# Ones, cleared strips and masks ahead of x, fifteen warm-up products, 24 filler products, and a new order on all engines

**Profiler page.** How to read it: one execution, slowest core, us unless ns; L and a number is a source line. 1 busy time by engine, 2 the same in 40 slices (tenths; PEclk the granted TensorE clock), 3 DMA queues, 4 the chain that set the end, 5 groups by cost and what they waited for, 6 DMA issues and landing times.

```text
span 83.2 us, 1807 instructions; the slowest of 8 cores (80.8 to 83.2 us)
## 1 busy us (share of the span) xinstructions
PE 65.0 (78%) x625; PEld 48.0 (58%) x630; DVE 52.2 (63%) x161; ACT 41.2 (49%) x125; POOL 35.0 (42%) x67
## 2 busy tenths in 40 slices
PE   0089985626989994999999999998699789899700
PEld 0089951514766561675776665795259369699600
DVE  0344028899179798490799553488778686657560
ACT  4190039757701308259627569782484458281500
POOL 3048899000000029999990210048403333736440
PEclk9999999999555999999999999999999999999996
DMA  0868350007300046000000000000000000000112
GB/s 19 220 146 294 72 164 0 0 0 254 124 4 8 4 150 232 4 0 8 0 4 0 8 8 0 0 8 0 0 0 0 0 0 0 8 0 0 32 32 63
DMA packets 3480, 3.88 MB, mean 47 GB/s; under 512 B 464, under 2 KB 2832, under 8 KB 3472
## 3 DMA queue, kind: packets, MB, share of 16 engines
q1 hardware_dynamic: 3328, 3.64, 14.3%
q10 hardware_dynamic: 144, 0.13, 0.5%
HBM read 1.90 MB, written 0.26 MB: 26 GB/s over the span
## 4 chain that ended last, share of the span: by engine, by line
PE 48%; DVE 27%; issue 6%; POOL 6%; ACT 5%; DMA 3%; POOLq 1%; DVEq 0%; ACTq 0%
DVE a_nmax L683 9%; PE bank_d L826 7%; DMA x_in<-in_x 3%; PE bank_b L962 3%; PE bank_a L819 2%; PE bank_b L1057 2%; ACT q_exp L502 2%; PE bank_b L1009 2%; PE bank_d L935 2%; PE bank_c L875 2%; DVE q_nmax L637 2%; DVE m_nmax L730 2%; PE bank_a L856 1%; PE bank_b L916 1%; PE bank_a L1009 1%
## 5 line engine op out<-in xcount | busy, mean ns | idle before, releaser
L424 POOL TENSOR_SCALAR W_neg<-W_sb,W_nthr 128x512 f32<-128x512 f32 x2 | 4.0, 2004 | 16.2 <-DVE W_nthr L616 16.2
L826 PE MATMUL bank_d<-ones 128*128 128x128 f32 x24 | 5.5, 428 | 4.4 <-DVE ones L604 4.4
L826 PEld LDWEIGHTS bank_d<-ones 128*128 128x128 f32 x24 | 5.2, 332 | 4.4 <-DVE ones L604 4.4
L434 POOL TENSOR_SCALAR p_var<-p_mv 128x1 f32<-128x1 f32 x4 | 0.8, 191 | 14.7 <-DVE p_mv L722 14.6
L531 ACT ACTIVATE probs<-bank_d 128x512 f32<-128x512 f32 x9 | 5.6, 617 | 0.7 <-remote 0.5
L962 PE MATMUL bank_b<-probs,v_head 128*32 128x128 f32 x160 | 5.2, 275 | 0.2 <-DVE y L717 0.2
L683 DVE TENSOR_REDUCE a_nmax<-bank_c 128x2 f32<-128x512 f32 (+1 forms) x7 | 4.8, 682 | 0.5 <-PE bank_c L916 0.5
L683 DVE TENSOR_REDUCE a_nmax<-bank_b 128x2 f32<-128x512 f32 (+1 forms) x5 | 3.4, 683 | 2.4 <-PE bank_b L916 2.4
L683 DVE TENSOR_REDUCE a_nmax<-bank_a 128x2 f32<-128x512 f32 (+1 forms) x7 | 4.6, 682 | 0.4 <-remote 0.4
L962 PEld LDWEIGHTS bank_b<-probs,v_head 128*32 128x32 f32 x160 | 4.1, 109 | 0.9 <-ACT probs L531 0.6
L531 ACT ACTIVATE probs<-bank_a 128x512 f32<-128x512 f32 x5 | 3.1, 616 | 2.7 <-remote 2.7
(11 more groups left out here) (262 smaller groups left out, 223.8 us busy)
## 6 DMA issues: line engine op xcount, KB each, us to landing
strips<-kq_parts SPq DMA_DIRECT2D x6, 256.0 KB, 2.5
W_sb<-in_W SPq DMA_DIRECT2D x1, 512.0 KB, 6.1
pfV_sb<-in_pfV SPq DMA_DIRECT2D x1, 320.0 KB, 2.9
pfKT_sb<-in_pfKT SPq DMA_DIRECT2D x1, 256.0 KB, 4.9
out<-x_out SPq DMA_DIRECT2D x4, 64.0 KB, 1.6
KT_sb<-in_KT SPq DMA_DIRECT2D x1, 192.0 KB, 2.8
V_sb<-in_V SPq DMA_DIRECT2D x1, 192.0 KB, 5.2
x_in<-in_x SPq DMA_DIRECT2D x1, 128.0 KB, 2.6
```

The costliest lines, as they stand in the source:

```text
L424: nc.gpsimd.tensor_scalar(W_neg[:, i, :], W_sb[:, i, :], W_nthr[:, i:i + 1], 1.0, ALU.is_lt, ALU.mult)\
L826: mm(A.d[:, 0:P], ones[:], ones[:], start=True, stop=True)
```

**Starting point.**

- median of 3 runs: 85.78 us (85.75 to 85.91)
- profiled execution, own time: 85.12 us
- its span, slowest core: 83.2 us (cores 80.8 to 83.2)
- busy: PE, DVE, ACT, POOL: 65.0, 52.2, 41.2, 35.0 us
- x of A and B landed: 3.46 us
- DVE normalises A's two tiles: 6.06 to 6.66 us

**Reference program.**

```python
# x: (16, 256, 128) f32; pattention(x, K, V) = softmax(x K^T * 128**-0.5) V
x  = layernorm(x_in)
h  = layer_norm(x)
q, k, v = pattention(h, qK, qV), pattention(h, kK, kV), pattention(h, vK, vV)
o  = causal_sdpa(q, k, v)                  # 16 heads of 8
x1 = pattention(o, pK, pV) + x
y  = pattention(layer_norm(x1), fK, fV) + x1      # fK, fV: (512, 128)
x2 = x_in + layernorm(y)
z  = layernorm(x2)
u  = relu(z @ quantize(W1).T + b1) @ quantize(W2).T + b2  # quantize: threshold at half of mean(|W|)
out = x2 + layernorm(u)
```

**Change tried.** DVE writes the ones and A's strips before it waits for x. GpSimd makes both masks before the first inverse root, and quantises both weights in one go. SyncE loads the quantised weights W second instead of seventh, and V next to last. PE runs 15 warm-up products instead of 12, and 24 filler products of the same kind between other steps: eight into the upper part of bank d (`fill_opening`), sixteen in pairs into banks that are free at that point (`fill`). The lists of steps of all engines and the assignment of banks are laid out anew. No step of the computation is taken out.

```diff
-        WARM = 12
+        WARM = 15
@@ SyncE
             in_order([
-                (load_x, A), (load, KT_sb[:], KT, K_loaded), (load, b1_sb[:], b[:, 0:FC], b_loaded),
+                (load_x, A), (load, b1_sb[:], b[:, 0:FC], b_loaded),
+                (load, W_sb[:].rearrange("p a c -> p (a c)"), W, W_loaded), (load, KT_sb[:], KT, K_loaded),
                 (load, pfKT_sb[:, NP:NP + NF], pfKT[:, NP:NP + NF], pf_loaded),
-                (load, V_sb[:].rearrange("p a c -> p (a c)"), V, V_loaded),
-                (load, W_sb[:].rearrange("p a c -> p (a c)"), W, W_loaded), (load_pK,),
-                (load, pfV_sb[:].rearrange("p a c -> p (a c)"), pfV, pf_loaded),
-                (load, b2_sb[:], b[:, FC:FC + C], b_loaded)])
+                (load, pfV_sb[:].rearrange("p a c -> p (a c)"), pfV, pf_loaded), (load_pK,),
+                (load, V_sb[:].rearrange("p a c -> p (a c)"), V, V_loaded), (load, b2_sb[:], b[:, FC:FC + C], b_loaded)])
...
-                (stack_high, A), (stack_low, A), (move_max, A, 0), (stack_high, B), (stack_low, B), (move_max, A, 1),
+                (stack_high, A), (stack_low, A), (stack_high, B), (stack_low, B), (move_max, A, 0), (move_max, A, 1),
@@ GpSimd
-                (make_ident,), (qkv_rstd, A), (qkv_rstd, B), (x1_rstd, A), (x1_rstd, B), (make_row_mask,), (clear_v, A),
-                (clear_v, B), (make_col_mask,), (quantize, 0), (keep_x1, A, 0), (keep_x1, B, 0), (keep_x1, A, 1),
+                (make_ident,), (make_row_mask,), (make_col_mask,), (qkv_rstd, A), (qkv_rstd, B), (x1_rstd, B),
+                (clear_v, A), (clear_v, B), (quantize, 0), (quantize, 1), (keep_x1, B, 0), (keep_x1, B, 1),
+                (x1_rstd, A), (keep_x1, A, 0), (proj_rstd, A, 0), (keep_x1, A, 1), (proj_rstd, A, 1), (proj_rstd, B, 0),
...
@@ ScalarE
-                (qkv_exp, A, 1, 'q'), (qkv_exp, A, 1, 'k'), (qkv_exp, B, 0, 'q'), (qkv_exp, A, 0, 'v'),
-                (qkv_exp, B, 0, 'k'), (k_prob_T, A), (q_prob_T, A), (qkv_exp, A, 1, 'v'), (k_high, A), (q_high, A),
-                (qkv_exp, B, 1, 'q'), (qkv_exp, B, 1, 'k'), (qkv_exp, B, 0, 'v'), (qkv_exp, B, 1, 'v'), (k_prob_T, B),
-                (weight_sums,), (k_high, B), (q_prob_T, B), (max_T, A, 0), (q_high, B), (attn_exp, A, 0), (max_T, A, 1),
+                (qkv_exp, A, 1, 'q'), (qkv_exp, A, 1, 'k'), (qkv_exp, A, 0, 'v'), (qkv_exp, A, 1, 'v'),
+                (qkv_exp, B, 0, 'q'), (k_prob_T, A), (q_prob_T, A), (qkv_exp, B, 0, 'k'), (k_high, A), (q_high, A),
+                (qkv_exp, B, 1, 'q'), (qkv_exp, B, 1, 'k'), (qkv_exp, B, 0, 'v'), (qkv_exp, B, 1, 'v'), (weight_sums,),
+                (k_prob_T, B), (q_prob_T, B), (k_high, B), (q_high, B), (max_T, A, 0), (attn_exp, A, 0), (max_T, A, 1),
...
@@ VectorE
-                (qkv_stats, B), (make_ones,), (qkv_stats, A), (qkv_ln, A), (qkv_ln, B), (qkv_max, A, 0),
+                (make_ones,), (clear_strips, A), (qkv_stats, A), (qkv_stats, B), (qkv_ln, A), (qkv_ln, B),
...
-                (clear_strips, A), (v_rsum, A), (qkv_max, B, 1), (k_low, A), (qk_prob, B, 0, 'q'), (v_prob_T, A),
-                (q_low, A), (qk_rsum, B, 1), (qk_prob, B, 1, 'k'), (v_rsum, B), (v_out, A), (v_prob_T, B), (v_out, B),
-                (qk_prob, B, 1, 'q'), (k_low, B), (attn_max, A, 0), (attn_max, A, 1), (q_low, B), (weight_threshold,),
-                (attn_max, A, 2), (attn_max, B, 0), (proj_o, A, 0), (attn_max, B, 1), (proj_max, A, 0),
+                (qkv_max, B, 1), (v_rsum, A), (v_prob_T, A), (k_low, A), (qk_prob, B, 0, 'k'), (qk_rsum, B, 1),
+                (qk_prob, B, 0, 'q'), (q_low, A), (qk_prob, B, 1, 'k'), (qk_prob, B, 1, 'q'), (v_rsum, B),
+                (v_prob_T, B), (v_out, A), (v_out, B), (k_low, B), (weight_threshold,), (q_low, B), (attn_max, A, 0),
+                (attn_max, A, 1), (attn_max, A, 2), (attn_max, B, 0), (proj_o, A, 0), (attn_max, B, 1),
...
@@ TensorE
+            def fill_opening(s):
+
+                mm(s.d[:, T:T + P], ones[:], ones[:], start=True, stop=True)
+
+            def fill(name, times):
+
+                await_bank(A, name)
+                for _ in range(times):
+                    mm(bank_of(A, name)[:, 0:P], ones[:], ones[:], start=True, stop=True)
...
                 owner, name, at = user_before(s, step, g)
+                if name.startswith("fill"):
+                    return
...
-                (warm,), (qkv_ln_T, A), (qkv_ln_T, B), (qkv_logits, A, 0), (qkv_logits, A, 1), (qkv_logits, B, 0),
-                (qkv_logits, B, 1), (k_prob_T, A), (q_prob_T, A), (k, A), (q, A), (v_prob_T, A), (v, A), (k_prob_T, B),
-                (v_prob_T, B), (k, B), (v, B), (row, A, 0), (weight_sums,), (q_prob_T, B), (row, A, 1), (max_T, A, 0),
-                (q, B), (row, A, 2), (col, A, 0), (max_T, A, 1), (row, B, 0), (pv, A, 0), (col, A, 1), (att_T, A, 0),
+                (warm,), (qkv_ln_T, A), (fill_opening, A), (fill_opening, A), (qkv_ln_T, B), (qkv_logits, A, 0),
+                (qkv_logits, A, 1), (qkv_logits, B, 0), (qkv_logits, B, 1), (fill_opening, A), (fill_opening, A),
+                (fill_opening, A), (fill_opening, A), (fill_opening, A), (k_prob_T, A), (fill_opening, A),
+                (q_prob_T, A), (k, A), (q, A), (v_prob_T, A), (v, A), (fill, "fill6", 2), (v_prob_T, B), (k_prob_T, B),
+                (q_prob_T, B), (v, B), (k, B), (q, B), (weight_sums,), (row, A, 0), (row, A, 1), (fill, "fill7", 2),
+                (max_T, A, 0), (fill, "fill3", 2), (row, A, 2), (fill, "fill0", 2), (col, A, 0), (max_T, A, 1),
+                (row, B, 0), (pv, A, 0), (col, A, 1), (fill, "fill4", 2), (att_T, A, 0), (col, A, 2), (o_T, A, 0),
...
+                (mix_out, A, 1), (mix_prob_T, B, 0, 0), (z_T, A, 0), (mix_prob_T, B, 0, 1), (fill, "fill1", 2),
...
+                (up, B, 1, 1), (down, B, 0), (down, B, 1), (fill, "fill5", 2), (fill, "fill2", 2)])
```

More of the change, by code:

```diff
@@ L108, in build_block @@
         pool_prep = Track(sem("pool_prep"), ["zero_ident", "ident", "power", "zero_ident_bf", "ident_bf", "zero_row",
-                                             "row_mask", "v_zero0", "v_one0", "v_zero1", "v_one1", "zero_col",
-                                             "col_mask"])
+                                             "row_mask", "zero_col", "col_mask", "v_zero0", "v_one0", "v_zero1",
+                                             "v_one1"])
         act_prep = Track(sem("act_prep"), ["strips_k1", "strips_q1"])
@@ L257, in build_block @@
         USES = [
[L258 to L276, removed]
+                (A, "fill6", (1,)), (A, "sums", (0,)), (A, "row0", (3, 1, 5, 2)), (A, "row1", (6, 4, 0, 7)),
@@ new lines, in build_block @@
+                (A, "fill7", (3,)), (A, "max_T0", (1,)), (A, "fill3", (5,)), (A, "row2", (3, 2, 5, 1)),
+                (A, "fill0", (6,)), (A, "col0", (4, 0, 7, 6)), (A, "max_T1", (3,)), (B, "row0", (2, 5, 1, 4)),
+                (A, "out0", (0,)), (A, "col1", (7, 6, 3, 2)), (A, "fill4", (5,)), (A, "att_T:0", (1,)),
+                (A, "col2", (0, 4, 5, 7)), (A, "o_T:0", (6,)), (B, "row1", (1, 3, 2, 0)), (B, "max_T0", (4,)),
+                (A, "out1", (5,)), (B, "row2", (7, 4, 6, 1)), (A, "logits:0", (3,)), (B, "col0", (2, 0, 3, 7)),
@@ new lines, in build_block @@
+                (A, "prob_T:0", (5,)), (A, "att_T:1", (4,)), (B, "max_T1", (6,)), (A, "out:0", (2,)),
+                (A, "o_T:1", (1,)), (B, "out0", (5,)), (A, "logits:1", (0,)), (B, "att_T:0", (4,)), (A, "ln_T:0", (3,)),
+                (B, "col1", (7, 6, 1, 2)), (B, "o_T:0", (5,)), (A, "mix_logits:0", (0,)), (B, "logits:0", (3,)),
+                (B, "col2", (4, 5, 7, 6)), (A, "prob_T:1", (1,)), (A, "mix_prob_T0:0", (2,)),
+                (A, "mix_prob_T1:0", (0,)), (B, "prob_T:0", (3,)), (A, "out:1", (1,)), (A, "mix_out:0", (2,)),
@@ new lines, in build_block @@
+                (B, "out:0", (3,)), (B, "out1", (0,)), (A, "ln_T:1", (4,)), (B, "ln_T:0", (1,)), (B, "att_T:1", (5,)),
+                (A, "mix_logits:1", (7,)), (B, "o_T:1", (6,)), (B, "logits:1", (3,)), (B, "mix_logits:0", (0,)),
+                (B, "prob_T:1", (4,)), (A, "mix_prob_T0:1", (2,)), (A, "mix_prob_T1:1", (5,)), (B, "out:1", (6,)),
+                (A, "mix_out:1", (1,)), (B, "mix_prob_T0:0", (7,)), (A, "z_T:0", (3,)), (B, "mix_prob_T1:0", (4,)),
+                (A, "fill1", (2,)), (B, "ln_T:1", (5,)), (A, "up01:0", (0,)), (B, "mix_logits:1", (6,)),
@@ new lines, in build_block @@
+                (B, "mix_out:0", (3,)), (A, "up23:0", (1,)), (B, "mix_prob_T0:1", (7,)), (B, "mix_prob_T1:1", (2,)),
+                (A, "z_T:1", (4,)), (B, "mix_out:1", (5,)), (A, "up01:1", (6,)), (A, "down:0", (3,)),
+                (B, "z_T:0", (7,)), (A, "up23:1", (2,)), (B, "up01:0", (4,)), (A, "down:1", (0,)), (B, "z_T:1", (1,)),
+                (B, "up23:0", (5,)), (B, "up01:1", (7,)), (B, "up23:1", (6,)), (B, "down:0", (2,)), (B, "down:1", (3,)),
+                (A, "fill5", (1,)), (A, "fill2", (4,))]
@@ L465, in _ @@
             in_order([
```

(83 more changed lines are left out.)

**After the run.** New time over old: 0.924, so faster.

The kernel takes 79.28 us (median of 4 runs, 79.14 to 79.36) against 85.77 us for the kernel before (85.65 to 85.91): a ratio of 0.924, 95% interval 0.9217 to 0.9264. The profiled execution took 79.36 us; before it took 85.12 us, 0.65 us less than its median, so the two traces (spans 77.5 and 83.2 us) show 5.7 of the 6.5 us.

The account below looks back on a forecast made before the run. It took PE's late warm-up and DVE's strip writes on the chain, then half clock on the slowest core, to set the end: 85.78 - 4.0 - 1.0 + 0.9 = 81.7 us, range 80.0 to 83.6 us.

Parts of the forecast that it names:

- the two moves ahead of x: Opening: warm-up started early saves 2.1 us, A's strips written in the wait for x 1.9 us; together 4.0 us at most.
- the clock: About 6 us of half clock on the slowest core; if fillers keep the clock up, 1.0 us saved.
- 0.9 us given back by the new order and the fillers: Second sequence's work and weight sums ahead of A's rows, plus fillers inside PE's busy stretch: about 0.9 us lost.
- the stretch of the attention maxima: Twelve DVE maxima in a row, four taking 2.40 us, set the pace; no gain from the new order counted there.
- the tail: New order of the last forty microseconds, PE nearly always busy: neutral within a microsecond.
- the early warm-up: Opening on PE: fifteen products from near 0.9 us, 0.46 us each, end near 7.8 instead of 9.87 us; 2.1 us saved.
- A's strips: Two DVE strip writes, 0.91 us each, leave the chain at 15.84 to 17.83 us for the wait for x; 1.9 us saved.
- The strongest way to slower: Late V, masks holding GpSimd's first inverse root, fillers and worse tail: about 86.5 us; slower by over 0.2% has chance 0.04.

**Why the prediction had the direction right and the size wrong.**

I predicted 81.7 us, as 85.78 less 4.0 us for the two moves ahead of x, less 1.0 us for the clock, plus 0.9 us given back by the new order and the fillers. Measured: 79.28 us, outside the range of 80.0 to 83.6 us. The steps that failed are the 1.0 us for the clock, which was 1.6 us, and the nothing that I put on the stretch of the attention maxima and on the tail, which gained 0.6 and 0.5 us by the new order alone.

The cause of the gain is threefold. Between the slowest cores of the two traces, 5.7 us apart, 1.9 us come from the early warm-up, 2.3 us from A's strips and the new order together, and 1.6 us from the clock that the fillers hold. That is read from the starts of DVE's first maximum of logits (of A's queries, keys and values), of its first and last attention maximum, and the end. A lapse is a stretch of half clock inside the span; all numbers in us:

| kernel, core | lapse | first maximum of logits | to first attention maximum | to last | to the end |
|---|---|---|---|---|---|
| before, 0 | 20.4 to 27.2 | 11.78 | 12.83 | 19.99 | 38.6 |
| before, 3 | none | 10.93 | 11.82 | 19.40 | 38.6 |
| before with ones, strips and 15 products early and eight fillers, 5 | none | 8.98 | 11.98 | 19.41 | 38.6 |
| after with the strips put back, 0 | none | 9.82 | 12.49 | 18.81 | 38.1 |
| after, 5 | none | 9.91 | 10.60 | 18.82 | 38.1 |

The whole times say the same. The kernel before with ones, strips and 15 warm-up products early took 83.67 us (2.1 less than 85.8), the eight opening fillers on top gave 81.61 us (2.1 less again), and all the rest of the change 79.28 us (2.3 less; the table has 1.4, 0.6 and 0.5). The first two are one execution each, and the runs come from more than one chip, on which the kernel before took 85.4 to 85.9 us.

- **An early warm-up, forecast 2.1 us, is worth 1.9 to 2.0 us.** The size was right: the first maximum of logits comes 1.87 us earlier, and with ones made late and 12 products the changed kernel took 81.1 to 81.4 us, about 2.0 us more. The reason was half wrong. I let fifteen products take 6.9 us at the rate of the twelve; on the slowest core they took 4.96 us and ended at 6.00 us, as the second half ran at twice the rate (on core 7 they ended at 7.33 us). But the key weights, now loaded behind 512 KB of W, landed at about 8.9 us there, and PE sat idle 0.84 us for them. I named V as the load that might be late; it was KT.
- **A's strips, forecast 1.9 us, and 0.9 us given back by the new order and the fillers: right in sum, wrong one by one.** The sum of 1.0 us in the stage up to the rows came out as 1.2 us (11.82 to 10.60). But the strips' 1.9 us (12.49 to 10.60) are there only in the new order. In the old order their move saved nothing (11.82 to 11.98 us), because there the rows wait for the last transfer of keys and queries into the strips, which was issued no earlier. And the new order costs 0.7 us with the strips left in their place (11.82 to 12.49 us) but gains 1.4 us with them moved (11.98 to 10.60). The fillers cost nothing: without them a core with full clock spans 76.6 to 77.3 us, with them 76.3 to 77.5. That the sum came out is in part luck: I took the time of the strips on the chain for the gain and didn't ask what would end last without them.
- **The clock, forecast 1.0 us.** This was mis-sized: on the slowest core before it cost 1.6 us. Core 3's lead of 2.4 us over core 0 has three parts. The warm-up products stayed at the slow rate to their end on core 0 and sped up from 7.8 us on core 3 (0.85 us). The lapse, which began at 20.4 us, ahead of the attention maxima, cost 1.0 us up to the first of them and 0.6 us among them, and none of it was made up behind. I had discounted the lead because DVE's maxima set the pace afterwards. In the new order without fillers a lapse of that length costs more, as it falls among the maxima: 20.9 to 21.1 us from first to last instead of 18.8, so 2.1 to 2.3 us. As the time is that of the slowest of eight cores, a lapse on a part of the cores is paid nearly every time: without fillers at least 20 of 30 cores counted had one, some in each of six executions, with all fillers none of 32. The Trainium skill, "TensorE: Matmul & The Clock Gate", Terms, puts the penalty at the time throttled times one less the ratio. By that rule a lapse of 6.8 us at half clock costs an estimated 3.4 us; the stages above show less, 1.6 us before and 2.1 to 2.3 us without fillers.
- **The stretch of the maxima at nothing, the tail neutral within a microsecond.** From the first to the last attention maximum the new order takes 18.8 instead of 19.4 us on cores that hold the clock, and behind it 38.1 instead of 38.6 us. The tail is within what I allowed; for the maxima the sum had no term. Which moves of the new order carry these gains, and the 1.4 us ahead of the rows, wasn't tried.

Of the 2.4 us that I missed, the clock makes 0.6, the maxima 0.6, the tail 0.5 and the two other steps nothing between them. The remaining 0.7 us is not in the traces, as the profiled execution of the kernel before was 0.65 us faster than its median; it isn't traced to a step.

The strongest way to slower that I named (late loads and masks, fillers and a worse tail) did not come about: the masks were done on GpSimd at 4.58 us, and its first step for A's inverse root started at 4.67 us, where it was 4.97 us before. DVE had finished the statistics for it by 4.33 us, so the masks held it 0.3 us at most.

**What to carry to other kernels.**

Where a granted-clock row dips after a thin stretch of PE, products that nobody reads are free as long as PE is waiting there. The lapse that they prevent cost 1.6 us in the kernel before and 2.1 to 2.3 us in the new order. Put them at the thin stretch that the dip follows, also where DVE sets the pace: with the opening ones alone nine of sixteen cores still had a lapse. Compare all cores before pricing this, and stage by stage: the core that kept the clock shows what the repaired slow one will do, but a part of its lead can have another origin (0.85 of 2.4 us here). Fill the wait for the first input with every constant, clear and mask there is. Don't take the time of a step on the chain for the gain of moving it; check which transfer or engine then ends last. A's strips took 1.9 us on the chain and moving them gained nothing until the order behind them was changed too.
